# An LSTM over 256 steps on one core: transposing x and h in groups of 32 rows inside one loop, with a rearranged start

## The chip, the core and the metric

The kernel runs on one core of one Trainium2 chip. The metric is the device time of one execution in microseconds. The core's engines work side by side and meet through semaphores: TensorE (PE; its weight loads are listed apart as PEld), VectorE (DVE), ScalarE (ACT), GpSimd (POOL), and SyncE (SP), which here only issues DMAs.

## The reference

A one-layer LSTM with a residual connection: x has 8 sequences of 256 steps with 256 features, the hidden state has 256 elements, and the initial hidden state is `cond`. What is returned is x plus all hidden states.

```python
def _lstm(x, h0, Wx, Wh, b):                      # x (8,256,256), Wx, Wh (256,1024)
    xW = jnp.einsum('ntd,dk->ntk', x, Wx) + b
    def step(carry, xw_t):
        prev_h, prev_c = carry
        a = xw_t + prev_h @ Wh
        i, f, o = (sigmoid of the first three quarters of a)
        g = jnp.tanh(a[:, 3 * H:])
        next_c = f * prev_c + i * g
        next_h = o * jnp.tanh(next_c)
        return ((next_h, next_c), next_h)
    ...
return x + hs                                     # hs: h of every step
```

## The kernel before

All work hangs on the chain from one step's h to the next one's. h is kept transposed: 128 elements on the partitions, two halves (c=0 and c=1), and 8 columns, one for each sequence; the tile `h` holds four steps side by side. The gates of a step stand in PSUM (`gates_ps`). ACT first copies ("seeds") the precomputed projection x·Wx+b of that step there (L212), and PE adds h·Wh to it with 128 fp32 weight loads of 128x32 (`recur`, L366). It multiplies with all four kept steps where that gives a 32-column form, and only the columns of one step are read.

Within a step (PE: `step`, L371) PE begins with the products that need only h's half 0 as soon as `h_ready0` comes, then takes those with half 1 in the order F, I, G, O. ACT applies sigmoid (L228 the forget gate, L232 input and cell gate, L236 the output gate) and tanh (L240); DVE computes f·c (L282), the new c (L286) and the new h (L291, two halves). h's half 0 releases the next step on PE.

The projection of the next 16 steps is spread over the current 16: at the end of each step, PE does one eighth of one half of it (L403, a 128x128 fp32 matmul on a piece of Wx and `xT`). SP loads that piece, 64 KB, afresh from DRAM for each step (L153), and DVE evacuates a finished eighth after every odd step (L266).

In PE's program, two loops are nested: blocks of 16 steps, and in a block four turns of four steps. At the end of each block, PE transposes the block's 128 rows of h (`turn_h`, L358, from `hist`, which ACT filled every four steps at L221) and the 128 rows of x for the block after next (`turn_x`, L353). DVE then copies the transposed x to `xT` (L272) and adds x to the transposed h (L277). All of x for that addition is loaded into `y` at the start (L165 to L168). In each block, SP also loads 128 rows of x (L149, behind step 1) and stores 128 rows of the result (L183, behind step 6). Each of these transfers stands directly behind a piece of Wx in SP's order, so it is issued once that piece has been.

Before the loop: identity matrix (POOL, L193 and L195), loads, some matmuls on the identity without a result (L409, `warm_up`), the transposes of the first 18 steps of x, of `cond` and of b (L416 to L424), the projection of those 18 steps in one go (L435, two halves of Wx, eight PSUM regions), its evacuation by DVE in 16 instructions (L266), `turn_x`, the two seeds, and the loop. At the end the last group of h is turned by itself (L455), added (L347) and stored (L188).

## Time and profile before

| | us |
|---|---|
| median of 3 runs | 501.96 (501.51 to 502.37) |
| the profiled execution, its own time | 503.71 |
| its span on the core | 501.9 |
| PE busy | 484.4 (97%) |
| ACT busy | 355.3 (71%) |
| DVE busy | 306.3 (61%) |
| POOL busy | 0.7 (0%) |
| mean granted clock of PE | 0.983 |

The span runs from the first instruction to the last. Busy shares are means over the whole span; in this kernel, which repeats a short step 256 times, PE is busy all the time and yet is waited for by others and waits for them within each step. So the length of one step and what lengthens single steps are read from stretches of the timeline.

### The profile page before, as it was taken

Reading aid. Unit: us, or ns where it says so; the run is one execution under the profiler, and the core shown is the slowest. Engines: PE = TensorE matmul, PEld = TensorE weight load, DVE = VectorE, ACT = ScalarE, POOL = GpSimd, SP = SyncE. Lnnn points to the kernel's source line nnn. Section 1 sums busy time; section 2 is a strip of 40 time slices with the busy share of each in tenths; the row PEclk is TensorE's granted clock in tenths of the full one; section 3 lists DMA queues with packets and bytes.
Section 4 is the critical chain, followed back from the end, with each engine's and each line's share of the span. In section 5 each row is a group of like instructions: output and inputs, shape, how many; then the busy total and the mean of one; then the engine's idle time right before and its main releaser. Section 6 shows DMA issues by size and latency. Waiting matters only on the chain.

```text
span 501.9 us, 72823 instructions
## 1 busy us (share of the span) xinstructions
PE 484.4 (97%) x33419; PEld 423.1 (84%) x33419; DVE 306.3 (61%) x1733; ACT 355.3 (71%) x2625; POOL 0.7 (0%) x6
## 2 busy tenths in 40 slices
PE   7789999999999999999999999999999999999996
PEld 7678888888888888888888888888888888888885
DVE  3446666666666566666666666666666666666665
ACT  1357777776777777776777777777777777777774
POOL 0000000000000000000000000000000000000000
PEclk9769999999999999999999999999999999999999
DMA  8311111211111121111111111121111112111110
GB/s 271 116 40 36 44 44 37 58 38 44 48 48 48 32 58 38 48 48 43 47 38 47 46 44 48 39 56 38 43 48 47 47 33 57 37 46 48 42 47 23
DMA packets 44679, 25.82 MB, mean 51 GB/s; under 512 B 4972, under 2 KB 44124, under 8 KB 44636
## 3 DMA queue, kind: packets, MB, share of 16 engines
q1 hardware_dynamic: 44204, 23.85, 16.8%
q10 hardware_dynamic: 432, 1.57, 0.9%
q14 instruction: 38, 0.31, 0.2%
q8 instruction: 5, 0.08, 0.1%
HBM read 23.31 MB, written 2.10 MB: 51 GB/s over the span
## 4 chain that ended last, share of the span: by engine, by line
PE 89%; ACT 5%; issue 2%; DVE 1%; DMA 1%; SPq 0%; DVEq 0%
PE gates_ps L366 66%; PE proj_ps L403 20%; ACT scan L232 2%; DMA x_lead<-in_x_dram 1%; ACT f_gate L228 1%; DVE h L291 1%; ACT o_gate L236 1%; PE gates_ps L435 1%; ACT tanh_c L240 1%; PE turn_ps L353 1%; PE turn_ps L358 1%; ACT gates_ps L212 1%; DVE xproj L266 0%; PE gates_ps L409 0%; PE proj_ps L435 0%
## 5 line engine op out<-in xcount | busy, mean ns | idle before, releaser
L366 PEld LDWEIGHTS gates_ps<-h,wh 128*32 128x32 f32 x32768 | 327.2, 110 | 52.2 <-DVE h L291 35.8
L366 PE MATMUL gates_ps<-h,wh 128*32 128x32 f32 (+1 forms) x32768 | 355.8, 193 | 6.9 <-issue 3.2
L228 ACT ACTIVATE f_gate<-gates_ps 128x8 f32<-128x8 f32 x512 | 91.0, 178 | 107.0 <-PE gates_ps L366 105.5
L282 DVE TENSOR_TENSOR scan<-f_gate,states 128x8 f32<-128x8 f32 x512 | 81.7, 160 | 118.4 <-ACT f_gate L228 118.4
L403 PE MATMUL proj_ps<-xT,wx_piece 128*128 128x128 f32 x512 | 124.8, 326 | 2.0
L286 DVE TENSOR_TENSOR_SCAN states<-scan 128x24 f32<-128x24 f32 x512 | 106.4, 208 | 29.9 <-ACT scan L232 0.9
L240 ACT ACTIVATE tanh_c<-states 128x8 f32<-128x8 f32 x512 | 108.7, 212 | 0.1
L291 DVE TENSOR_TENSOR h<-o_gate,tanh_c 128x8 f32<-128x8 f32 x512 | 85.9, 168 | 31.9
L212 ACT COPY gates_ps<-xproj 128x48 f32<-128x48 f32 x508 | 101.5, 200 | 0.0
L232 ACT ACTIVATE scan<-gates_ps 128x16 f32<-128x16 f32 x512 | 98.7, 193 | 3.9
L403 PEld LDWEIGHTS proj_ps<-xT,wx_piece 128*128 128x128 f32 x512 | 76.8, 189 | 16.7 <-issue 0.8
L236 ACT ACTIVATE o_gate<-gates_ps 128x8 f32<-128x8 f32 x512 | 69.6, 170 | 0.1
L266 DVE TENSOR_SCALAR xproj<-proj_ps,bias 128x128 f32<-128x128 f32 x129 | 45.1, 350 | 0.9 <-PE proj_ps L403 0.6
L221 ACT COPY hist<-h 128x64 f32<-128x64 f32 x63 | 15.5, 246 | 14.1 <-DVE h L291 14.1
L212 ACT COPY gates_ps<-xproj_lead 128x48 f32<-128x48 f32 x4 | 0.8, 204 | 14.5 <-DVE xproj L266 14.5
L409 PE MATMUL gates_ps<-ident 128*128 128x128 f32 x32 | 7.0, 406 | 1.5 <-POOL ident L195 1.5
L353 PE MATMUL turn_ps<-ident,x_rows 128*128 128x128 f32 x34 | 6.5, 274 | 1.8 <-DVE xproj L266 1.8
L272 DVE COPY xT<-turn_ps 128x256 f32<-128x256 f32 x17 | 7.2, 425 | 1.0 <-PE turn_ps L353 0.3
L409 PEld LDWEIGHTS gates_ps<-ident 128*128 128x128 f32 x32 | 6.4, 307 | 1.5 <-POOL ident L195 1.5
L277 DVE TENSOR_TENSOR y<-turn_ps,y 128x256 f32<-128x256 f32 x16 | 6.7, 418 | 0.0
L358 PE MATMUL turn_ps<-ident,hist 128*128 128x128 f32 x32 | 6.1, 273 | 0.0
L353 PEld LDWEIGHTS turn_ps<-ident,x_rows 128*128 128x128 f32 x34 | 4.2, 141 | 2.0 <-DVE xproj L266 2.0
(45 smaller groups left out, 32.3 us busy)
## 6 DMA issues: line engine op xcount, KB each, us to landing
wx_piece<-in_L_cond_Wx_dram SPq DMA_DIRECT2D x256, 64.0 KB, 1.9
y<-in_x_dram SPq DMA_DIRECT2D x15, 128.0 KB
out_dram<-y SPq DMA_DIRECT2D x15, 128.0 KB
x_rows<-in_x_dram SPq DMA_DIRECT2D x14, 128.0 KB
wx<-in_L_cond_Wx_dram ACTq DMA_DIRECT2D x2, 512.0 KB, 4.1
wh<-in_L_cond_Wh_dram ACTq DMA_DIRECT2D x1, 512.0 KB, 6.5
wh<-in_L_cond_Wh_dram SPq DMA_DIRECT2D x1, 512.0 KB, 6.8
x_rows<-in_x_dram SPq DMA_DIRECT2D x3, 112.0 KB
```

The lines of the kernel that those rows point to most:

```text
L212: nc.scalar.copy(gates_ps[:, banks, 0:2 * W].rearrange("p r (g w) -> p r g w", w=W)[:, :, :, at:at + N], places[:, banks, :, :]).then_inc( ...
L228: nc.scalar.activation(f_gate[:, c:c + 1, :], preact(t, 2 * c, 1), ACT.Sigmoid).then_inc(f_ready[c], 1)
L232: nc.scalar.activation(i_and_g(c), preact(t, 2 * c + 1, 2), ACT.Sigmoid).then_inc(scan_ready[c], 1)
L236: return nc.scalar.activation(o_gate[:, c:c + 1, :], preact(t, 4 + c, 1), ACT.Sigmoid)
L240: return nc.scalar.activation(tanh_c[:, c, :], c_of(c), ACT.Tanh)
L266: return nc.vector.tensor_scalar(to[:, 0:steps, at:at + N], ps[:, start * N:(start + steps) * N].rearrange("p (t n) -> p t n", n=N), GAIN[ ...
L282: nc.vector.tensor_tensor(scan_add(c)[:, 2, :], f_gate[:, c, :], c_of(c), ALU.mult).then_inc(scan_ready[c], 1)
L286: nc.vector.tensor_tensor_scan(states[:, c, :], scan[:, c, 0, :], scan[:, c, 1, :], 0.0, ALU.mult, ALU.add).then_inc(c_ready[c], 1)
L291: nc.vector.tensor_tensor(h[:, c, t % KEPT, :], o_gate[:, c, :], tanh_c[:, c, :], ALU.mult).then_inc(h_ready[c], 1)
L353: last = nc.tensor.transpose(turn_ps[:, P * c:P * (c + 1)], x_rows[:, P * c:P * (c + 1)], ident[:, :])
L366: last = nc.tensor.matmul(gates_ps[cols * j:cols * (j + 1), bank, at:at + N * (z1 - z0)], wh[:, c, col:col + cols], h[:, c, z0:z1, :].rear ...
L403: last = nc.tensor.matmul(proj_ps[:, 0:P], wx_piece[z][:, :], xT[:, c, :], start=(c == 0), stop=(c == NC - 1), skip_group_check=True)
```

## The change

The two nested loops become one loop over groups of four steps, and all per-block work becomes per-group work on 32 rows:

- `turn_h` transposes the four steps in `h` itself (32 columns as weights, two instructions), between the O gates and the projection piece of the group's first step. `hist` and ACT's copies into it go. DVE's write of the new h waits at that step for `h_turned`, since it overwrites what is being turned. DVE's addition is of 32 rows per group, and so is the store.
- `turn_quad` transposes 32 rows of x behind the projection piece of the group's third step. ACT copies the result to a quarter of `xT_next` (`copy_quad`); once in 16 steps POOL copies `xT_next` to `xT`.
- PE's waits ahead of the projection piece (the piece's arrival, `xproj_ready`, `xT_ready`) are gathered by POOL, which gives one signal per step, `piece_go`, with a memset of one element (at a block's first step with that copy). The wait for `early_seeded` goes; `late_seeded` becomes `seeded`.
- SP loads 32 rows of y per group and no longer all of it at the start; each group has three transfers of 32 rows.
- At the start, x comes first on SP's queue, then half of Wx; b and `cond` come first on ACT's queue. ACT runs one sigmoid early. The first projection's eight regions are evacuated by DVE (four) and ACT (four), one instruction each, and `turn_x` stands after the first finished region. POOL zeroes the padded tiles. There are fewer warm-up matmuls.

```diff
-    KEPT = 4
-    TURNS = BLOCK // KEPT
-    W = KEPT * N
+    NBODY = T // BODY
+    QUAD = BODY * N
+    PER = BLOCK // BODY
+    W = QUAD
...
+        first_ps = [proj_ps, *(gates_ps[:, i, :] for i in range(BANKS)), turn_ps]
+        FIRST_ORDER = (NM - 1, *range(NM - 1))
+        BY_DVE, BY_ACT = FIRST_ORDER[0:NC * 2], FIRST_ORDER[NC * 2:NM]
...
+            def load_quad(g):
+                t0 = FIRST + BLOCK + BODY * g
+                t0, t1 = (t0, min(t0 + BODY, T)) if t0 < T else (T - BODY, T)
+                sp.dma_start(x_quad[0:(t1 - t0) * N, :], x_steps[t0:t1]).then_inc(x_quad_loaded, 16)
+            def load_y(w):
+                sp.dma_start(y[:, w, :], x_steps[BODY * w:BODY * (w + 1)]).then_inc(y_loaded[w % 4], 16)
+            def store_y(w):
+                sp.wait_ge(y_ready, w + 1)
+                sp.dma_start(out_steps[BODY * w:BODY * (w + 1)], y[:, w, :]).then_inc(y_stored, 16)
...
+            sp.dma_start(wx[:, 0, :], Wx[0:P, :]).then_inc(wx_loaded[0], 16)
+            sp.dma_start(x_rows[:, :], x_steps[FIRST:FIRST + BLOCK]).then_inc(x_rows_loaded, 16)
+            sp.dma_start(wh[:, 0, :], Wh[0:P, :]).then_inc(wh_loaded, 16)
+            for i in range(BODY):
                 load_piece(i)
...
+            load_quad(0)
+            load_y(0)
+            load_y(1)
+            for w in range(NBODY):
+                for s in range(BODY):
+                    t = BODY * w + s
+                    if t + BODY < T:
...
+                        load_piece(t + BODY)
+                    if s == 0 and w + 2 < NBODY:
+                        load_y(w + 2)
+                    if s == 2 and w > 0:
+                        store_y(w - 1)
+                    if s == 2 and w + 1 < NBODY:
+                        sp.wait_ge(x_turned, w + 3)
+                        load_quad(w + 1)
+            store_y(NBODY - 1)
+            sp.wait_ge(y_stored, 16 * NBODY)
...
+            for tile in (xproj_first, *xproj):
+                nc.gpsimd.memset(tile[:, :, :], 0.0).then_inc(pads_set, 1)
+            for w in range(NBODY):
+                for s in range(BODY):
+                    t = BODY * w + s
+                    if s == 2:
+                        pool.wait_ge(x_quad_loaded, 16 * (w + 1))
+                        if w > 0:
+                            pool.wait_ge(y_ready, w)
+                    if t % NC == 0:
+                        pool.wait_ge(xproj_ready, BLOCK + t)
+                    pool.wait_ge(piece_loaded[s], 16 * (w + 1))
+                    if t % BLOCK == 0:
+                        pool.wait_ge(x_copied, t + 1)
+                    if t % BLOCK == 0 and t > 0:
+                        pool.wait_ge(piece_done, NM + t)
+                        nc.gpsimd.tensor_copy(xT[:, :, :], xT_next[:, :, :]).then_inc(piece_go, 1)
+                    else:
+                        nc.gpsimd.memset(signal[:, t:t + 1], 0.0).then_inc(piece_go, 1)
...
         def _(act):
-            for c in range(NC):
-                act.dma_start(wx[:, c, :], Wx[P * c:P * (c + 1), :]).then_inc(wx_loaded[c], 16)
-            act.dma_start(wh[:, 0, :], Wh[0:P, :]).then_inc(wh_loaded, 16)
-            def seed(t, banks, done):
-                if t < LEAD:
+            act.dma_start(b_in[:, :], b.rearrange("(m p) -> m p", p=P)).then_inc(b_loaded, 16)
+            act.dma_start(cond_in[:, :], cond[:, :]).then_inc(cond_loaded, 16)
+            act.dma_start(wx[:, 1, :], Wx[P:2 * P, :]).then_inc(wx_loaded[1], 16)
+            act.dma_start(wh[:, 1, :], Wh[P:2 * P, :]).then_inc(wh_loaded, 16)
...
+            def copy_quad(w):
+                act.wait_ge(x_turned, w + 3)
+                nc.scalar.copy(xT_next[:, :, QUAD * (w % PER):QUAD * (w % PER + 1)],
+                               turn_ps[:, 0:NC * QUAD].rearrange("p (c r) -> p c r", c=NC)).then_inc(x_copied, BODY)
...
+            act.wait_ge(zeros_set, 1)
+            nc.scalar.activation(o_gate[:, :, :], states[:, :, 0:N], ACT.Sigmoid)
+            act.wait_ge(bias_set, 2)
+            act.wait_ge(pads_set, 3)
+            for m in BY_ACT:
+                q, c = divmod(m, NC)
+                at = N * PLACE[q, c]
+                act.wait_ge(piece_done, FIRST_ORDER.index(m) + 1)
+                nc.scalar.activation(xproj_first[:, :, at:at + N],
+                                     first_ps[m][:, 0:FIRST * N].rearrange("p (t n) -> p t n", n=N), ACT.Identity,
+                                     bias=bias[:, m:m + 1], scale=GAIN[q]).then_inc(xproj_ready, NC)
+            seed(0, early)
+            seed(0, late).then_inc(seeded, 1)
...
-                if t and t % KEPT == 0:
-                    keep_h(t // KEPT - 1)
+                if t % BODY == BODY - 1:
+                    copy_quad(t // BODY)
...
+            def add_x(w):
+                dve.wait_ge(y_loaded[w % 4], 16 * (w // 4 + 1))
+                dve.wait_ge(h_turned, NC * (w + 2))
+                nc.vector.tensor_tensor(y[:, w, :], turn_ps[0:QUAD, H_AT:H_AT + D], y[:, w, :], ALU.add).then_inc(y_ready, 1)
...
+                    if t % BODY == 0:
+                        dve.wait_ge(h_turned, NC * (t // BODY) + c + 1)
+                    nc.vector.tensor_tensor(h[:, c, t % BODY, :], o_gate[:, c, :], tanh_c[:, c, :], ALU.mult
                                             ).then_inc(h_ready[c], 1)
...
+            dve.wait_ge(x_turned, 2)
+            nc.vector.tensor_copy(xT[:, :, :].rearrange("p c r -> p (c r)"), turn_ps[:, H_AT:H_AT + NC * P]
+                                  ).then_inc(x_copied, 1)
...
+            dve.wait_ge(pads_set, 3)
+            for m in BY_DVE:
+                copy_proj(FIRST_ORDER.index(m) + 1, m, xproj_first, FIRST, first_ps[m], 0).then_inc(xproj_ready, NC)
...
+                    if s % BODY == 0 and (k or s):
+                        add_x(PER * k + s // BODY - 1)
+            add_x(NBODY - 1)
...
+                    last = nc.tensor.transpose(turn_ps[:, H_AT + P * c:H_AT + P * (c + 1)], x_rows[:, P * c:P * (c + 1)], ident[:, :])
+                last.then_inc(x_turned, 1)
+            def turn_quad():
+                for c in range(NC):
+                    last = nc.tensor.transpose(turn_ps[:, QUAD * c:QUAD * (c + 1)], x_quad[:, P * c:P * (c + 1)],
+                                               ident[0:QUAD, 0:QUAD])
                 last.then_inc(x_turned, 1)
...
-                    last = nc.tensor.transpose(turn_ps[:, H_AT + P * c:H_AT + P * (c + 1)],
-                                               hist[:, c, :, :].rearrange("p t n -> p (t n)"), ident[:, :])
-                last.then_inc(h_turned, 1)
-            def recur(c, q, to, z0=0, z1=KEPT, cols=U):
+                    nc.tensor.transpose(turn_ps[0:QUAD, H_AT + P * c:H_AT + P * (c + 1)],
+                                        h[:, c, :, :].rearrange("p t n -> p (t n)"), ident[:, :]).then_inc(h_turned, 1)
...
                 pe.wait_ge(h_ready[0], t + (s + 1))
-                pe.wait_ge(early_seeded, t + (s + 1))
...
+                if s == 0:
+                    turn_h()
                 c = s % NC
-                if c == 0:
-                    pe.wait_ge(xproj_ready, t + (BLOCK + s))
-                if s == 0:
-                    pe.wait_ge(xT_ready, t0 + 2 * BLOCK)
-                pe.wait_ge(piece_loaded[z], 4 * t + 16 * (s // KEPT + 1))
-                last = nc.tensor.matmul(proj_ps[:, 0:P], wx_piece[z][:, :], xT[:, c, :], start=(c == 0), stop=(c == NC - 1),
+                pe.wait_ge(piece_go, t + (s + 1))
+                last = nc.tensor.matmul(proj_ps[:, 0:P], wx_piece[s][:, :], xT[:, c, :], start=(c == 0), stop=(c == NC - 1),
                                         skip_group_check=True)
                 last.then_inc(piece_done, 1)
+                if s == 2:
+                    turn_quad()
...
-            warm_up(12)
+            warm_up(6)
...
-            warm_up(4)
...
+                for m in FIRST_ORDER:
                     last = nc.tensor.matmul(first_ps[m][:, 0:FIRST * N], wx[:, c, P * m:P * (m + 1)], xT_first[:, c, :],
                                             start=(c == 0), stop=(c == NC - 1), skip_group_check=True)
                     if c == NC - 1:
                         last.then_inc(piece_done, 1)
+                    if c == NC - 1 and m == NM - 1:
+                        pe.wait_ge(x_rows_loaded, 16)
+                        turn_x()
             pe.wait_ge(xproj_ready, BLOCK)
-            pe.wait_ge(x_rows_loaded, 16)
-            turn_x()
             pe.wait_ge(wh_scaled, 1)
-            with pe.Fori(0, T, BLOCK) as t0:
-                with pe.Fori(t0, t0 + BLOCK, BODY) as t:
-                    for s in range(BODY):
-                        step(t0, t, s)
-                pe.wait_ge(hist_ready, t0 + (BLOCK - KEPT))
-                turn_h()
-                pe.wait_ge(x_rows_loaded, t0 + 2 * BLOCK)
-                turn_x()
+            pe.wait_ge(seeded, 1)
```

How the order of instructions moves, in PE's program at the first of four steps, before (L366 the recurrent products, L403 the projection piece; REGISTER_ALU and ISA rows are waits and counts of PE's sequencer):

```order
L366 MATMUL gates_ps<-h,wh 32x24 x4
L366 MATMUL gates_ps<-h,wh 32x32 x4
L399 REGISTER_ALU
L401 REGISTER_ALU [waits xproj_ready]
L402 ISA [waits xT_ready]
L403 MATMUL proj_ps<-xT,wx_piece 128x128 [waits piece_loaded0]
L375 REGISTER_ALU
L366 MATMUL gates_ps<-h,wh 32x32 [waits early_seeded,h_ready0]
```

and after (L398 recurrent products, L391 the transposes of h, L433 the projection piece):

```order
L398 MATMUL gates_ps<-h,wh 32x8 x8
L398 MATMUL gates_ps<-h,wh 32x32 x8
L398 MATMUL gates_ps<-h,wh 32x24 x4
L398 MATMUL gates_ps<-h,wh 32x32 x4
L391 MATMUL turn_ps<-ident,h 32x128 x2
L433 MATMUL proj_ps<-xT,wx_piece 128x128 [waits piece_go]
L408 REGISTER_ALU
L398 MATMUL gates_ps<-h,wh 32x32 [waits h_ready0]
```

The two transposes stand ahead of the projection piece; three sequencer instructions and the wait for `early_seeded` are gone.

In PE's program at the end of a block of 16 steps before (L358 the transposes of h, L353 those of x, L443 and L444 the two loops):

```order
L403 MATMUL proj_ps<-xT,wx_piece 128x128 [waits piece_loaded3]
L444 ISA
L444 COMPARE_AND_BRANCH
L447 REGISTER_ALU
L358 MATMUL turn_ps<-ident,hist 128x128 [waits hist_ready]
L358 MATMUL turn_ps<-ident,hist 128x128
L449 REGISTER_ALU
L353 MATMUL turn_ps<-ident,x_rows 128x128 [waits x_rows_loaded]
L353 MATMUL turn_ps<-ident,x_rows 128x128
L443 REGISTER_ALU
L443 COMPARE_AND_BRANCH
```

and after, at the third step of every group of four (L385 the transposes of 32 rows of x):

```order
L398 MATMUL gates_ps<-h,wh 32x16 x4
L398 MATMUL gates_ps<-h,wh 32x32 x4
L433 MATMUL proj_ps<-xT,wx_piece 128x128 [waits piece_go]
L385 MATMUL turn_ps<-ident,x_quad 128x32 x2
L408 REGISTER_ALU
L398 MATMUL gates_ps<-h,wh 32x32 [waits h_ready0]
```

The four transposes between two blocks are gone, together with the inner loop; two short ones follow every third step's projection piece.

In SP's program, one block before (L153 pieces of Wx, L149 rows of x to be turned, L183 the store):

```order
L153 DMA wx_piece<-in_L_cond_Wx_dram 128x128 [waits piece_done] x11
L149 DMA x_rows<-in_x_dram 128x1x256 [waits x_turned]
L153 DMA wx_piece<-in_L_cond_Wx_dram 128x128 [waits piece_done] x5
L183 DMA out_dram<-y 16x8x256 [waits y_ready]
L153 DMA wx_piece<-in_L_cond_Wx_dram 128x128 [waits piece_done] x11
```

and one group after, of which a block has four (L171 pieces, L163 rows for the addition, L167 the store, L160 rows to be turned):

```order
L171 DMA wx_piece<-in_L_cond_Wx_dram 128x128 [waits piece_done] x2
L163 DMA y<-in_x_dram 32x1x256
L171 DMA wx_piece<-in_L_cond_Wx_dram 128x128 [waits piece_done] x2
L167 DMA out_dram<-y 4x8x256 [waits y_ready]
L160 DMA x_quad<-in_x_dram 32x1x256 [waits x_turned]
```

Two transfers of 128 rows per 16 steps have become three of 32 rows per four steps, two of them behind the third piece.

## Rows read from the trace of the kernel before

**Rows 1.** The page, part 4: share of the chain that ended last, by engine.
```profile
PE 89%; ACT 5%; issue 2%; DVE 1%; DMA 1%; SPq 0%; DVEq 0%
```
**Rows 2.** Timeline 250 to 262, steps: start us, us, engine, line, operation, count, [idle before].
```profile
252.20 1.26 PEld L366 LDWEIGHTS gates_ps<-h,wh 128*32 128x32 f32 x128 [0.19 <-DVE h L291]
...
253.50 0.30 PEld L403 LDWEIGHTS proj_ps<-xT,wx_piece 128*128 128x128 f32 x2
...
253.99 1.26 PEld L366 LDWEIGHTS gates_ps<-h,wh 128*32 128x32 f32 x128 [0.19 <-DVE h L291]
...
255.42 0.30 PEld L403 LDWEIGHTS proj_ps<-xT,wx_piece 128*128 128x128 f32 x2 [0.17 <-issue]
...
255.57 0.45 DVE L291 TENSOR_TENSOR h<-o_gate,tanh_c 128x8 f32<-128x8 f32 x2
...
255.84 1.26 PEld L366 LDWEIGHTS gates_ps<-h,wh 128*32 128x32 f32 x128
```
**Rows 3.** Chain of waits, end of a block (start, us, what); line L358 over the span.
```profile
261.22 0.22 PE turn_ps L358 x2
...
L358 PE MATMUL turn_ps<-ident,hist x32: 272/273/273, 54.0 to 497.2; 128*128 128x128 f32 x32
```
**Rows 4.** Timeline 234 to 241.2: the step with a 128-row load.
```profile
235.76 1.26 PEld L366 LDWEIGHTS gates_ps<-h,wh 128*32 128x32 f32 x128 [0.19 <-DVE h L291]
...
236.16 0.56 SPq L149 DMA_DIRECT2D x_rows<-in_x_dram  x1
...
237.64 1.26 PEld L366 LDWEIGHTS gates_ps<-h,wh 128*32 128x32 f32 x128 [0.28 <-DVE h L291]
```
**Rows 5.** Timeline 411 to 417: the same place with a 112-row load.
```profile
413.27 1.26 PEld L366 LDWEIGHTS gates_ps<-h,wh 128*32 128x32 f32 x128 [0.19 <-DVE h L291]
...
413.68 0.91 SPq L149 DMA_DIRECT2D x_rows<-in_x_dram  x1
...
415.07 1.26 PEld L366 LDWEIGHTS gates_ps<-h,wh 128*32 128x32 f32 x128 [0.19 <-DVE h L291]
```
**Rows 6.** Chain of waits, 0 to 30 us.
```profile
1.48 6.98 DMA x_lead<-in_x_dram
...
11.06 0.48 PE proj_ps L435 x2
...
16.03 0.26 PE turn_ps L435 x2
...
17.73 0.27 DVE xproj L266
...
18.79 1.36 PE gates_ps L366 x82
...
21.30 1.18 issue
```
**Rows 7.** Windows of five steps: us, PE, PEld, DVE, ACT, POOL busy, granted clock, DMA, GB/s.
```profile
20.39:34.04 13.65, 11.01 (x521) 9.39 (x520) 4.98 (x27) 6.07 (x43) 0.00 (x0) 0.50 0.12 34
34.04:42.99 8.95, 8.92 (x651) 7.84 (x652) 5.28 (x32) 6.66 (x51) 0.00 (x0) 1.00 0.12 35
```
**Rows 8.** Timeline 495 to 502: the end.
```profile
498.52 0.40 DVE L347 TENSOR_TENSOR y_last<-proj_ps,y_last 32x256 f32<-32x256 f32 x1
498.63 0.57 SPq L186 DMA_DIRECT2D out_dram<-y  x1
499.24 0.71 SPq L188 DMA_DIRECT2D out_dram<-y_last  x1
```
**Rows 9.** POOL by line: busy us, mean ns of one, idle before.
```profile
L195 POOL TENSOR_SCALAR_AFFINE_SELECT ident<-ident 128x128 f32<-128x128 f32 x1 | 0.3, 294 | 0.2 <-POOL ident L193 0.2
L193 POOL MEMSET ident<- 128x128 f32 x1 | 0.2, 205 | 0.3 <-POOLq L471 0.3
```
**Rows 10.** Timeline 0 to 20; and the page's part 5, ACT's copy of h.
```profile
18.37 1.28 ACT L228 ACT_TABLE_LOAD   x1
...
L221 ACT COPY hist<-h 128x64 f32<-128x64 f32 x63 | 15.5, 246 | 14.1 <-DVE h L291 14.1
```

More of the change, by code:

```diff
@@ L57, in lstm_residual_kernel @@
         wh = sb("wh", [P, NC, 4 * HID])
-        wx_piece = [sb(f"wx_piece{s}", [P, P]) for s in range(KEPT)]
+        wx_piece = [sb(f"wx_piece{s}", [P, P]) for s in range(BODY)]
         b_in = sb("b_in", [NM, P])
@@ L113, in lstm_residual_kernel @@
         x_rows_loaded = sem("x_rows_loaded")
-        y_loaded = sem("y_loaded")
-        piece_loaded = [sem(f"piece_loaded{s}") for s in range(KEPT)]
+        x_quad_loaded = sem("x_quad_loaded")
+        y_loaded = [sem(f"y_loaded{i}") for i in range(4)]
+        piece_loaded = [sem(f"piece_loaded{s}") for s in range(BODY)]
         y_stored = sem("y_stored")
@@ L215, in keep_h @@
-            def keep_h(group):
-                for c in range(NC):
-                    act.wait_ge(h_ready[c], KEPT * (group + 1) + 1)
-                if group % TURNS == TURNS - 1:
-                    act.wait_ge(h_turned, group // TURNS + 1)
-                at = KEPT * ((group + 1) % TURNS)
-                nc.scalar.copy(hist[:, :, at:at + KEPT, :].rearrange("p c t n -> p c (t n)"),
-                               h[:, :, :, :].rearrange("p c t n -> p c (t n)")).then_inc(hist_ready, KEPT)
+                return nc.scalar.copy(gates_ps[:, banks, 0:2 * W].rearrange("p r (g w) -> p r g w", w=W)[:, :, :, at:at + N],
+                                      places[:, banks, :, :])
@@ L257, in _ @@
                 if t + 1 < T:
[L258 removed]
+                    seed(t + 1, late).then_inc(seeded, 1)
         @block.vector
@@ L369, in recur, with step @@
                 return last
-            def step(t0, t, s):
-                z = s % KEPT
-                one = ((z - 1) % KEPT, (z - 1) % KEPT + 1)
+            def step(t, s):
+                z = (s - 1) % BODY
+                one = (z, z + 1)
                 pe.wait_ge(h_ready[0], t + (s + 1))
-                pe.wait_ge(early_seeded, t + (s + 1))
                 for q in (F, I, G):
@@ L438, in _ @@
                         last.then_inc(piece_done, 1)
+                    if c == NC - 1 and m == NM - 1:
+                        pe.wait_ge(x_rows_loaded, 16)
+                        turn_x()
             pe.wait_ge(xproj_ready, BLOCK)
-            pe.wait_ge(x_rows_loaded, 16)
-            turn_x()
             pe.wait_ge(wh_scaled, 1)
-            with pe.Fori(0, T, BLOCK) as t0:
-                with pe.Fori(t0, t0 + BLOCK, BODY) as t:
-                    for s in range(BODY):
-                        step(t0, t, s)
-                pe.wait_ge(hist_ready, t0 + (BLOCK - KEPT))
-                turn_h()
-                pe.wait_ge(x_rows_loaded, t0 + 2 * BLOCK)
-                turn_x()
+            pe.wait_ge(seeded, 1)
+            pe.wait_ge(x_copied, 1)
+            with pe.Fori(0, T, BODY) as t:
+                for s in range(BODY):
+                    step(t, s)
             for c in range(NC):
                 pe.wait_ge(h_ready[c], T + 1)
-            pe.wait_ge(xproj_ready, BLOCK * (NBLK + 1))
-            for c in range(NC):
-                last = nc.tensor.transpose(proj_ps[0:W, P * c:P * (c + 1)], h[:, c, :, :].rearrange("p t n -> p (t n)"),
-                                           ident[:, :])
-            last.then_inc(h_turned, 1)
+            pe.wait_ge(x_copied, T + 1)
+            turn_h()
 _INS = ['x', 'cond_1024', 'L0_cond_Wx', 'L0_cond_Wh', 'L0_cond_b']
```

123 lines of the change are left out of this document (30 added, 93 removed).

## The prediction, written before the changed kernel was timed

> **What bounds the kernel now.** I read the page's chain first: 89% of it is PE [rows 1]. That looks as if PE's throughput set the time. The timeline of single steps says otherwise. A plain step runs from one start of the recurrent weight loads to the next, 252.20 to 253.99, 1.79 us, and each such start has a row note that PE had sat idle 0.19 for DVE's h [rows 2]. So the round trip PE, ACT, DVE and back to PE sets the step, and PE has little to spare: in a plain step the projection piece starts at 253.50, 1.30 into the step, and the next step 0.49 behind it; in the step that starts at 253.99 PE reaches the piece only at 255.42, 1.43 in, and the next step starts 0.42 behind that, with no idle time noted [rows 2]. So 0.42 is what the piece itself needs, PE's slack in a plain step is 0.49 - 0.42 = 0.07, and that first step of a group costs 255.84 - 253.99 - 1.79 = 0.06.
>
> Next, the length of a block. The transposes of h run from 54.0 to 497.2, 32 of them, two per block: 15 blocks in 443.2, 29.55 each [rows 3]. Sixteen plain steps are 16 x 1.79 = 28.64 (28.67 by the unrounded 1.792). The excess is 0.87 to 0.91; I use 0.88. Where it lies: four first steps at 0.06, 0.24; the step in which SP issues a 128-row load, 235.76 to 237.64, 1.88, is 0.09 too long [rows 4], and the store behind step 6, of the same size and place, is taken as alike, together 0.18; the rest, 0.46, is the end of the block, where the two pairs of transposes take 0.22 each [rows 3].
>
> Before the loop 18.79 us pass [rows 6], and the loop's first five steps take 13.65 where the next five take 8.95, at a granted clock of 0.50 (the 1.2 GHz level) against 1.00 (2.4 GHz) [rows 7]. Behind the last h there are about 4 us.
>
> Sums are made against the profiled execution: 503.71, with its span of 501.9. The median of the runs is 501.96, 1.75 less; the same difference in us is applied to it.
>
> **The loop, part by part.** Removed per block: 0.46 at the block end, 0.18 from the two large transfers, 0.24 of the first steps' sequencer work. That all of it goes is what the new order says; what comes in its place decides.
>
> (a) `turn_h`, four times a block. Two transposes of the pace of [rows 3], 0.11 each, stand ahead of the piece. PE: the piece starts at 1.30 + 0.22 = 1.52, the next step 0.42 later at 1.94, 0.15 over 1.79. It is less by what loading 32 columns of weights in place of 128 saves, at most about 0.08 of the piece's own start (0.30 for two loads against two passes at 0.11). DVE: h's write starts at 255.57, 1.58 into its step [rows 2], and now must wait for the first transpose, which starts at 1.30 and lasts 0.27 [rows 3], or 0.11 later if nothing hides its weight load (put at the pace of one transpose): 1.57 to 1.68, and some hundredths for the semaphore. That is a delay of 0.02 to 0.20. Both paths run side by side, so the later counts: bounds 0.03 and 0.21, and I take 0.12, near the PE path, since that is the one with a row for the same sequence.
>
> (b) `turn_quad`, four times a block, behind the piece: two weight loads and 32 columns each. Bounds: nothing, if they fit into the slack of 0.07, and two whole transposes less the slack, 0.22 - 0.07 = 0.15. With a quarter of the columns, 0.03 to 0.06 each, I take 0.04. ACT's copy of it is of the size of the copy that goes (128x64, 0.246 [rows 10]) and, like that one, stands where ACT waits for PE's first gates: nothing.
>
> (c) The waits through POOL. The signal of a step needs an event or two and a memset: 0.21 for 128 columns at most, after idle gaps of 0.2 to 0.3 behind another engine [rows 9]. What it waits for last comes, at the even steps, from DVE's evacuation, which begins in the first tenths of the step; the sum is near 1.0, before the 1.30 at which PE asks. Nothing; were it late, PE would be late with the piece alone, and 0.07 of that would still be free. Lower bound a gain of 0.02 per step where two sequencer waits are gone; those 0.24 are already counted.
>
> (d) SP: three transfers of 32 rows per group instead of two of 128 per block. Evidence that small ones cost nothing: a 112-row load in the same place, issued 0.41 into its step like the large one, leaves the step at 415.07 - 413.27 = 1.80 and its own issue lasts 0.91 against 0.56 [rows 4, 5]. The final 32-row store issues in 0.71 [rows 8]: by that it belongs to the slow-issued sort. I take nothing; the other end is rival A.
>
> Sum per block: 4 x (0.12 + 0.04) = 0.64, plus 0.10 for what I do not see (the loop's branch at every fourth step stays), against 0.88: -0.14, and over 16 blocks -2.2. By the low ends (0.03, 0, 0) it is 0.12 - 0.88 = -0.76, -12; by the high ones (0.21, 0.15, 0.10) 1.54 - 0.88 = +0.66, +10.6.
>
> **The start.** x's last rows are issued at 1.48 and land 6.98 later, at 8.46 [rows 6], among 2 MB of weights that two queues issue at once. In the new order only x and two small loads go ahead. Bounds: nothing, if all transfers are served evenly, and -3.3, a landing at half of the wait; but the projection needs Wx behind it. I take -2.4. The evacuation by DVE alone ends at 17.73 + 0.27 = 18.00, 1.71 after the last projection matmul at 16.03 + 0.26 [rows 6]; with two engines, one instruction each is left at that point, some 0.45: -1.25, and `turn_x` inside the projection adds 0.22 [rows 3]: -1.03. The second table load, 1.28 at 18.37 [rows 10], delays the first gate by about 0.3, and goes: -0.3. Against that stands the clock: with fewer warm-up matmuls more of the projection or of the first steps may fall into 0.50; five steps at that level cost 4.7 more [rows 7], of which a part, 1.18 at 21.30, is issue and no clock [rows 6]. I take +0.5, bounds 0 and +1.6. POOL's new memsets of the pads end well ahead of the evacuation: 6400 columns at (0.205 - 0.1) / 127 each are 5.3 us, started near 2. Sum -3.2, bounds 0 and -5.
>
> **The end.** The last addition ends at 498.92 and its store is issued only at 499.24, behind the block's store (498.63, 0.57 long) [rows 8]. Now there is one addition, behind one pair of transposes: 498.5. Gain 0.7, bounds 0.4 and 1.0.
>
> Sum: -2.2 - 3.2 - 0.7 = -6.1. The profiled execution comes to 497.6, the median to 501.96 - 6.1 = 495.9.
>
> **Rivals.**
> A, slower: each second transfer of a step delays the O gates as the 128-row load does [rows 4], by 0.09, since a 32-row transfer is the same strided form. Eight of them in a block (the load of y and the store; the third is issued later in its step) add 0.72, so the block has 1.46 against 0.88: +9.3 in the loop, -3.9 outside it, 507.4. It decides from 6.1 / 128 = 0.048 per transfer on. For it: both large ones do so. Against: [rows 5, 8]. Chance 0.12.
> B: `turn_h` at its high end, by DVE's wait: 4 x (0.20 + 0.04) + 0.10 = 1.06 per block, +2.9 in the loop: 501.96 + 2.9 - 3.9 = 501.0 at the worst, 498 in its middle (loop +0). For it: the write of h is the last link of the round trip, and the first transpose ends about when the write starts. Chance 0.22, with 498.
> C: POOL's copy to `xT`, once a block, holds up DVE. No row shows the two together; the nearest is 0.29 for a 128x128 select [rows 9], twice that for 256 columns. If DVE stands still for as much at its f·c or its new c, up to 0.4 a block is lost, 3 to 6 us: 499 to 502. Chance 0.07.
> By the Trainium skill, "SBUF — State Buffer", section "Who interferes with whom", GpSimd's ports are DVE's second pair, held exclusively; DVE's f·c reads two SBUF tensors, so C is what that rule asks for. In this trace POOL is done before DVE's loop begins, and no run here shows it yet.
> D: the start gains half, since the clock stands longer at 0.50: -1.6 instead of -3.2, 497.5; with Wx late as well, 499. Chance 0.12.
>
> **How the numbers follow.** The forecast has 0.47, with its own range 492 to 498. The range for 8 in 10 reaches down to 490 (the loop's low end counted by half) and up to 502.5, which takes in B, C and D and leaves out A. What a measurement of this kernel can tell from no change is 0.2%, 1.0 us. Faster: all of the forecast, nearly all of D, most of B and half of C, 0.80. Same: 0.07. Slower: A and the tail of B, 0.13.
>
> **What would show it.** The step that holds `turn_h` should last 1.89 to 1.95, its neighbours 1.79, the step with `turn_quad` 1.80 to 1.85; a block about 29.4. The steps in which a 32-row transfer is issued should have their O gates on time; if they last 1.88, A holds. If h's write in a group's first step is released by `h_turned` and not by ACT, B's path is the one that counts. The loop should begin near 16. PE waiting at its piece for `piece_go` would prove (c) wrong.

## The result and the profile after

The changed kernel takes 530.63 us in the median of 4 runs (529.72 to 531.23), the one before 502.16 in the same comparison: a ratio of 1.056 (1.053 to 1.059). The forecast was 495.9 (490 to 502.5), faster. It is 28.5 us slower, far outside the range and on the other side.

The page of the changed kernel, parts 1, 4 and 5 (busy us, share, instructions; shares of the chain that ended last; then busy us, mean ns of one | idle before), beside [rows 1]:

```profile
PE 513.6 (97%) x33597; PEld 448.6 (85%) x33597; DVE 307.2 (58%) x1747; ACT 352.4 (67%) x2630; POOL 24.8 (5%) x265
...
PE 95%; DMA 1%; issue 1%; ACT 1%; DVE 0%; SPq 0%; ACTq 0%; DVEq 0%
PE gates_ps L398 70%; PE proj_ps L433 17%; PE turn_ps L391 4%; PE turn_ps L385 3%; DMA wx<-in_L_cond_Wx_dram 1%; PE gates_ps L466 1%; DVE h L328 0%; ACT o_gate L262 0%; ACT scan L258 0%; PE turn_ps L466 0%; ACT f_gate L254 0%; ACT xproj_first L277 0%; ACT gates_ps L242 0%; SPq L175 0%; PE proj_ps L466 0%
...
L391 PE MATMUL turn_ps<-ident,h 128*32 128x128 f32 x130 | 25.8, 280 | 0.3 <-DVE h L328 0.3
...
L385 PE MATMUL turn_ps<-ident,x_quad 32*128 32x32 f32 x128 | 19.7, 234 | 0.0
...
L223 POOL COPY xT<-xT_next 128x256 f32<-128x256 f32 x15 | 6.0, 401 | 55.4 <-DVE xproj L304 55.4
```

The two kinds of transposes now hold 4% and 3% of the chain, 37 us of the span of 527.6 and more than the whole loss. That is no price of theirs: large transposes stood in the chain before too, and the 87% of the recurrent products and the projection pieces don't show what made single steps longer. What each part costs has to come from single steps, and from runs that move parts or leave them out.

By the starts of the recurrent loads, the first step of the profiled execution begins at 16.26 (before: 18.76) and the last one at 522.03 (before: 495.51). From step 16 on a whole block takes 31.35 us where it took 29.56. The end, from the last h to the last instruction, takes 3.57 against 4.34. So 29.0 us are lost in 255 steps, 2.5 gained at the start and 0.8 at the end; the sum is the 25.7 between the two spans.

Six steps of the changed kernel, from its timeline (start us, us, engine, line, operation, count, [idle before]), to be read against [rows 2]:

```profile
273.36 1.31 PEld L398 LDWEIGHTS gates_ps<-h,wh 128*32 128x32 f32 x128 [0.16 <-DVE h L328]
...
274.71 0.12 PEld L391 LDWEIGHTS turn_ps<-ident,h 128*32 128x32 f32 x2
...
274.84 0.30 PEld L433 LDWEIGHTS proj_ps<-xT,wx_piece 128*128 128x128 f32 x2
...
275.32 1.26 PEld L398 LDWEIGHTS gates_ps<-h,wh 128*32 128x32 f32 x128 [0.19 <-DVE h L328]
...
275.73 0.65 SPq L163 DMA_DIRECT2D y<-in_x_dram  x1
...
276.71 0.46 ACT L262 ACTIVATE o_gate<-gates_ps 128x8 f32<-128x8 f32 x2
...
277.12 1.37 PEld L398 LDWEIGHTS gates_ps<-h,wh 128*32 128x32 f32 x128 [0.19 <-DVE h L328]
...
278.53 0.30 PEld L433 LDWEIGHTS proj_ps<-xT,wx_piece 128*128 128x128 f32 x2
...
278.95 0.20 PEld L385 LDWEIGHTS turn_ps<-ident,x_quad 32*128 32x128 f32 x2
...
279.19 1.45 PEld L398 LDWEIGHTS gates_ps<-h,wh 128*32 128x32 f32 x128
...
279.43 0.65 SPq L167 DMA_DIRECT2D out_dram<-y  x1
...
280.12 0.65 SPq L160 DMA_DIRECT2D x_quad<-in_x_dram  x1
...
280.55 0.19 ACT L258 ACTIVATE scan<-gates_ps 128x16 f32<-128x16 f32 x1 [0.22 <-PE gates_ps L398]
...
281.15 1.30 PEld L398 LDWEIGHTS gates_ps<-h,wh 128*32 128x32 f32 x128 [0.17 <-DVE h L328]
...
283.11 1.66 PEld L398 LDWEIGHTS gates_ps<-h,wh 128*32 128x32 f32 x128 [0.19 <-DVE h L328]
...
283.35 0.17 DVE L328 TENSOR_TENSOR h<-o_gate,tanh_c 128x8 f32<-128x8 f32 x1 [0.30 <-ACT tanh_c L266]
...
285.26 0.35 PEld L398 LDWEIGHTS gates_ps<-h,wh 128*32 128x32 f32 x32 [0.16 <-DVE h L328]
```

The four steps from 273.36 take 1.96, 1.80, 2.07 and 1.96 where a plain step takes 1.79; the sixth, from 283.11, takes 2.15. What the reader is to see: in the third step `turn_quad` is followed by loads with no idle time noted, so PE is the limit there. In the second step, ACT's two O gates, 0.26 long together in an undisturbed step, take 0.46, since PE's second signal comes late behind SP's load of y; that delays h's second half and makes the third step late at its start. In the fourth step ACT waits 0.22 for PE behind SP's store. And DVE's write of h's second half at 283.35, the fifth step's, comes 0.3 after all it waits for, and so holds up the sixth.

Medians over all blocks, from the semaphore events in the trace, in us from a step's start: in the second step PE's last O-gate signal comes at 1.634 and not 1.443; in the fourth the last input-and-cell-gate signal at 1.334 and not 1.125. In the kernel before, behind its 128-row load, the first O-gate signal came at 1.425 and not 1.284. The issues end at 1.055, 0.89 and 0.96 of their steps: signals due 0.24 to 0.39 behind that end are late by 0.14 to 0.21, while signals due 0.16 or less behind it, and one due 0.23 behind the load of y, are on time. In the second step the projection piece behind the late signal starts on time, 1.305 into the step; in the fourth, with more products in line, it starts at 1.49, so there PE's work is held up too. This gives [rows 5] another reading: the 112-row load's issue is longer and ends at 1.28 to 1.32. The last O-gate signal is due 0.13 to 0.16 behind that and the piece's 0.5 behind it, and both are on time.

### The profile page after: what moved, and what is told of

Same layout as the page of the kernel before. It is cut to its first block, busy times and chain, and to the rows that moved or that the text cites. A ratio compares the mean times of both kernels' runs of the same rounds, so it can differ in the third digit from the quotient of the medians.

```text
span 527.6 us, 73310 instructions
## 1 busy us (share of the span) xinstructions
PE 513.6 (97%) x33597; PEld 448.6 (85%) x33597; DVE 307.2 (58%) x1747; ACT 352.4 (67%) x2630; POOL 24.8 (5%) x265
## 4 chain that ended last, share of the span: by engine, by line
PE 95%; DMA 1%; issue 1%; ACT 1%; DVE 0%; SPq 0%; ACTq 0%; DVEq 0%
PE gates_ps L398 70%; PE proj_ps L433 17%; PE turn_ps L391 4%; PE turn_ps L385 3%; DMA wx<-in_L_cond_Wx_dram 1%; PE gates_ps L466 1%; DVE h L328 0%; ACT o_gate L262 0%; ACT scan L258 0%; PE turn_ps L466 0%; ACT f_gate L254 0%; ACT xproj_first L277 0%; ACT gates_ps L242 0%; SPq L175 0%; PE proj_ps L466 0%
## 5 line engine op out<-in xcount | busy, mean ns | idle before, releaser
L398 PEld LDWEIGHTS gates_ps<-h,wh 128*32 128x32 f32 x32768 | 341.9, 110 | 50.1 <-DVE h L328 33.8
L398 PE MATMUL gates_ps<-h,wh 128*32 128x32 f32 (+1 forms) x32768 | 377.5, 193 | 6.4 <-issue 3.6
L433 PE MATMUL proj_ps<-xT,wx_piece 128*128 128x128 f32 x512 | 119.3, 315 | 0.0
L433 PEld LDWEIGHTS proj_ps<-xT,wx_piece 128*128 128x128 f32 x512 | 77.1, 190 | 9.6
L225 POOL MEMSET signal<- 1x1 f32 x241 | 14.9, 88 | 439.9 <-DVE xproj L304 423.9
L311 DVE TENSOR_TENSOR y<-turn_ps,y 32x256 f32<-32x256 f32 x64 | 26.2, 409 | 0.3 <-PE turn_ps L391 0.3
L391 PE MATMUL turn_ps<-ident,h 128*32 128x128 f32 x130 | 25.8, 280 | 0.3 <-DVE h L328 0.3
L247 ACT COPY xT_next<-turn_ps 128x64 f32<-128x64 f32 x64 | 13.6, 212 | 13.2 <-PE turn_ps L385 13.2
L385 PE MATMUL turn_ps<-ident,x_quad 32*128 32x32 f32 x128 | 19.7, 234 | 0.0
L385 PEld LDWEIGHTS turn_ps<-ident,x_quad 32*128 32x128 f32 x128 | 12.6, 136 | 7.8 <-issue 0.2
L391 PEld LDWEIGHTS turn_ps<-ident,h 128*32 128x32 f32 x130 | 7.4, 96 | 3.1 <-DVE h L328 0.5
L223 POOL COPY xT<-xT_next 128x256 f32<-128x256 f32 x15 | 6.0, 401 | 55.4 <-DVE xproj L304 55.4
```

The costliest lines, as they stand in the source:

```text
L385: last = nc.tensor.transpose(turn_ps[:, QUAD * c:QUAD * (c + 1)], x_quad[:, P * c:P * (c + 1)], ident[0:QUAD, 0:QUAD])
L391: nc.tensor.transpose(turn_ps[0:QUAD, H_AT + P * c:H_AT + P * (c + 1)], h[:, c, :, :].rearrange("p t n -> p (t n)"), ident[:, :]).then_inc ...
L398: last = nc.tensor.matmul(gates_ps[cols * j:cols * (j + 1), bank, at:at + N * (z1 - z0)], wh[:, c, col:col + cols], h[:, c, z0:z1, :].rear ...
L433: last = nc.tensor.matmul(proj_ps[:, 0:P], wx_piece[s][:, :], xT[:, c, :], start=(c == 0), stop=(c == NC - 1), skip_group_check=True)
```

## The experiments

Each kernel was compared with the kernel before on the same chip (502.9 to 503.9 there). The changed kernel stood beside a kernel before of 502.16, so a difference to its 530.63 is good to 1 or 2 us; its ratio is the firmer figure. Step times are medians in the profiled execution.

**Move the load of y** (theory: phase; rival: traffic).

```diff
                     if s == 0 and w + 2 < NBODY:
+                        sp.wait_ge(ig_done[1], t + 2)
                         load_y(w + 2)
```

> The changed kernel, but SP waits for the second input-and-cell-gate signal (ig_done1) of the step before it issues the load of y, so the issue moves from 0.41 to about 1.15 us into its step. Theory P (phase): an arrival of a PE signal that falls about 0.25 to 0.45 us behind the end of such an issue comes 0.14 to 0.21 late; moved there, nothing of PE's is due in that stretch. In every second step of a group the last O-gate signal comes at 1.44 again and not at 1.63, the third step is shorter by 0.105 (2.06 to 1.96), the step behind the stall of DVE by about 0.2: 48 x 0.105 + 16 x 0.2 = 8 us less, 522.5. Rival T (traffic): the transfer itself, wherever it starts, takes the time from PE: the delay moves to another signal and the time stays within 2 us of 530.6.

521.56 us, 1.037 (1.033 to 1.041) of before, 9.1 less than the changed kernel (9.7 by the ratios). The last O-gate signal of the second step is back at 1.443, the third step at 1.958, the sixth at 1.974.

**Move all three transfers.** The store waits in the same way; the load of `x_quad` goes to `s == 3` with that wait.

> The changed kernel with all three transfers of a group moved: the load of y as in the run before, the store to the same place in the fourth step, the load of the 32 rows to be turned to the same place in the next group's first step. Theory P: the fourth step falls from 1.955 to about 1.80 as well, 64 x 0.155 = 10 us, so some 18 us less in all, 512 to 513. Rival T: the same number of transfers, no more than 2 us of difference from 530.6.

510.24 us, 1.015 (1.011 to 1.018): 20.4 less (21.0 by the ratios). No signal of PE's is late any more behind a transfer; the fourth step is 1.795. SP's rows are as many and as long as before, only later in their steps, here 1.15 into each (timeline of this run):

```profile
264.44 1.26 PEld L401 LDWEIGHTS gates_ps<-h,wh 128*32 128x32 f32 x128 [0.19 <-DVE h L331]
...
265.59 0.65 SPq L163 DMA_DIRECT2D y<-in_x_dram  x1
...
266.24 1.26 PEld L401 LDWEIGHTS gates_ps<-h,wh 128*32 128x32 f32 x128 [0.19 <-DVE h L331]
...
268.20 1.26 PEld L401 LDWEIGHTS gates_ps<-h,wh 128*32 128x32 f32 x128
...
269.34 0.65 SPq L167 DMA_DIRECT2D out_dram<-y  x1
```

The traffic rival falls. 1.29 of the 2.68 us by which a block exceeds 16 plain steps belonged to the place of the transfers. The store and the load of `x_quad` were moved together; that the fourth step's delay is the store's is read from the times: its issue ends at 0.89, ahead of the late signal, and the other's only at 1.58, behind it.

**Shift DVE's program.**

```diff
+            for i in range(7):
+                nc.vector.memset(idle[:, i:i + 1], 0.0)
             nc.vector.memset(states[:, :, :], 0.0).then_inc(zeros_set, 1)
```

> The changed kernel with seven memsets of one element ahead of DVE's program. In the changed kernel DVE stands still for 0.33 at every 128th instruction from the same phase on, always the write of h's second half in the fifth of 16 steps. Theory F (instruction supply: DVE's program crosses a boundary of 128 instructions there): the stall moves seven instructions back, to the product f*c of that step, which waits 0.3 for ACT anyway; the fifth step's h comes on time, the sixth step falls from 2.15 to 1.80 (with its successor longer by 0.1, since the load of y then meets the O gates as elsewhere): 16 x 0.25 = 4 us less, 526.6. Rival: the stall belongs to that write (its wait for two signals, the addition behind it): the sixth step stays at 2.15 and the time at 530.6.

526.67 us, 1.046 (1.043 to 1.050), 4.0 less, as expected (4.9 by the ratios; in the profiles a block is 0.31 shorter, 5 us in all). The sixth step is 1.794. The write of h in the fifth step stands right behind its releaser again, though it waits for the same two signals as before (timeline of this run: both halves of h as one row with no idle time noted, the sixth step at 250.24, the seventh at 252.03):

```profile
250.02 0.33 DVE L329 TENSOR_TENSOR h<-o_gate,tanh_c 128x8 f32<-128x8 f32 x2
...
250.24 1.26 PEld L401 LDWEIGHTS gates_ps<-h,wh 128*32 128x32 f32 x128 [0.19 <-DVE h L329]
...
252.03 1.38 PEld L401 LDWEIGHTS gates_ps<-h,wh 128*32 128x32 f32 x128 [0.19 <-DVE h L329]
```

**The kernel before with its two transfers moved** (the same wait ahead of L149 and of L180 and L183).

> The kernel before, with its 128-row load and its store of each block moved by the same wait for ig_done1. Theory P: the third and the eighth step of a block fall from 1.875 and 1.89 to 1.79, 0.18 a block, 2.8 us less: 499.3. Rival T: the delay moves with the transfer, 502.2.

501.67 us, 0.9958 (0.9937 to 0.9978), or 2.1 us less (1.1 to 3.2): theory P is inside, rival T outside. The third and eighth steps are 1.794 and 1.795:

```profile
262.08 1.26 PEld L369 LDWEIGHTS gates_ps<-h,wh 128*32 128x32 f32 x128 [0.19 <-DVE h L294]
...
262.11 0.33 SPq L153 DMA_DIRECT2D wx_piece<-in_L_cond_Wx_dram  x1
...
263.26 0.56 SPq L149 DMA_DIRECT2D x_rows<-in_x_dram  x1
...
263.87 1.26 PEld L369 LDWEIGHTS gates_ps<-h,wh 128*32 128x32 f32 x128 [0.19 <-DVE h L294]
```

Beside [rows 4], the same load with the same issue of 0.56 now costs nothing.

**Leave out `turn_quad`** (on top of the moved transfers).

```diff
-                if s == 2:
-                    turn_quad()
+                if s == 2:
+                    last.then_inc(x_turned, 1)     # last: recur(0, O, 1)
```

> The run with all three transfers moved (510.2), but PE doesn't transpose the 32 rows of x at all; the signal is given by the last O-gate product with h's half 0, and ACT copies what stands in PSUM, so from step 34 on the projection is of wrong rows. Theory: the third step of a group lasts 1.96 for these two transposes alone: it falls to 1.79, 64 x 0.166 = 10.6 us less, 499.6. Rival: a part of it belongs to what else hangs on the third step (the piece's signal, which waits there for three more events, and ACT's copy): the step stays above 1.85.

One run, 500.76 us. The third step is 1.792, so all 0.166 belonged to the two transposes.

**`turn_quad` ahead of the piece.**

```diff
-                if s == 2:
+                if s == 3:                         # now ahead of the piece
                     turn_quad()
```

> The run with all three transfers moved (510.2), with the two transposes of x ahead of the fourth step's projection piece instead of behind the third's (ACT's copy moves to the next group's first step, and PE waits for that copy ahead of the O gates there). Theory L (position): behind the piece they begin only with the piece's second load done, 0.31 behind it, and stand in the way of the next step's loads; ahead of it they run in the time in which the piece waits for its own weights: the fourth step lasts 1.83 to 1.87, the third 1.79, 64 x 0.1 = 6 us less, 504. Rival W (work): 0.236 of PE wherever they stand, less a slack of 0.07: 1.96 in the fourth step, 510.

510.48 us, 1.014 (1.011 to 1.018), no change: the fourth step is 1.958 now and the third 1.792. My theory of the position fell; the rival holds. Timeline:

```profile
269.36 1.26 PEld L402 LDWEIGHTS gates_ps<-h,wh 128*32 128x32 f32 x128 [0.19 <-DVE h L332]
...
270.67 0.20 PEld L389 LDWEIGHTS turn_ps<-ident,x_quad 32*128 32x128 f32 x2
...
270.90 0.30 PEld L441 LDWEIGHTS proj_ps<-xT,wx_piece 128*128 128x128 f32 x2
...
271.32 0.18 PEld L402 LDWEIGHTS gates_ps<-h,wh 128*32 128x32 f32 x11
```

The piece starts 1.54 into the step instead of 1.30, so the two small transposes take 0.24, no less than two large ones (0.22, [rows 3]); from the piece to the next step it is 0.42, the least that it needs.

**`turn_h` on other data.**

```diff
-                                        h[:, c, :, :].rearrange("p t n -> p (t n)"), ident[:, :]).then_inc(h_turned, 1)
+                                        ident[:, 0:QUAD], ident[:, :]).then_inc(h_turned, 1)
...
-                    if t % BODY == 0:
-                        dve.wait_ge(h_turned, NC * (t // BODY) + c + 1)
```

> The run with all three transfers moved (510.2), but the group's two transposes of h take 32 columns of the identity in place of h, so that DVE's write of h needs not wait for them (what is added to x is wrong). PE's work is the same. By the changed kernel's trace, the first step is 1.917 because h's first half is written at 1.70 to 1.875, released by the transposes; PE alone, whose piece starts at 1.43 there, could go on at 1.43 + 0.42 = 1.85. Theory: 1.85, 64 x 0.065 = 4 us less, 506. Rival 1: PE's work sets it, 1.917 stays. Rival 2: the wait is all of it, 1.79, 8 us less.

One run, 504.89 us. The first step is 1.852 as worked out, h's first half on time at 1.752 (timeline: a first step at 262.05, its piece 1.43 in, the next step 0.42 behind that with no idle time noted):

```profile
262.05 1.26 PEld L398 LDWEIGHTS gates_ps<-h,wh 128*32 128x32 f32 x128 [0.19 <-DVE h L328]
...
263.48 0.30 PEld L433 LDWEIGHTS proj_ps<-xT,wx_piece 128*128 128x128 f32 x2
...
263.63 0.45 DVE L328 TENSOR_TENSOR h<-o_gate,tanh_c 128x8 f32<-128x8 f32 x2
...
263.90 1.26 PEld L398 LDWEIGHTS gates_ps<-h,wh 128*32 128x32 f32 x128
```

So of the 0.125 that `turn_h` costs, PE's work alone is 0.06, and DVE's wait, with the instructions that it takes, makes it 0.125. DVE's program is shorter by these instructions, 120 a block in place of 128, and its stall at the fifth step is gone here too.

**The kernel before with POOL's signal.** `piece_go` and POOL's loop as in the change, PE's three waits ahead of L403 replaced.

> The kernel before, with the waits ahead of the projection piece gathered by POOL into one signal, as in the changed kernel, and nothing else. Theory: PE's three sequencer instructions at the first step of a group go, the four first steps of a block fall from 1.82 to 1.88 to 1.79 or 1.80: 0.2 to 0.25 a block, 3 to 4 us less, 499 to 500 by a kernel before of 502 to 503. Rival: POOL's signal comes after 1.30 in the even steps and the time rises.

501.04 us, 0.9954 (0.9931 to 0.9978). The first steps of the groups inside a block are 1.793 to 1.796, the block's first 1.813.

**The kernel before with the moved transfers, POOL's signal and the changed start.**

> The kernel before with three things: its two transfers of a block moved (alone 0.9958 of before), POOL's single signal ahead of the projection piece (alone 0.9954), and the changed kernel's start. If the first two are independent (one shortens the third and eighth step, the other the first of each four) they give 0.9912, and the start 1 to 2.5 us more: 0.986 to 0.989 of before, some 496 to 498. Rival: the start gives nothing in the median, 0.991.

497.59 us, 0.9888 (0.9860 to 0.9917): it beats both kernels. Every step but the block's last (2.27) and its first (1.81) is 1.79 to 1.80.

**The kernel before with the changed start alone.**

> The kernel before with the changed kernel's start alone (x first, half of Wx behind it, an early sigmoid, the first projection evacuated by two engines, x turned inside it, fewer warm-up matmuls). The loop begins at 15.8 to 18.2 us in the profiles with this start and at 16.5 to 18.8 in those with the old one, so the profiles alone leave open what it gives. Theory: 1 to 2.5 us less, 0.995 to 0.998 of before. Rival: nothing, within 0.2%.

501.30 us, 0.9964 (0.9942 to 0.9985): 0.36% of 502.92 is 1.8 us, by the interval 0.8 to 2.9.

**The load of y with plain rows.**

```diff
-                sp.dma_start(y[:, w, :], x_steps[BODY * w:BODY * (w + 1)]).then_inc(y_loaded[w % 4], 16)
+                sp.dma_start(y[:, w, :], x[w % N, QUAD * (w // N):QUAD * (w // N + 1), :]).then_inc(y_loaded[w % 4], 16)
```

> The changed kernel, but each load of y takes 32 rows that lie one behind the other in DRAM (of one sequence) in place of four steps of eight sequences, so that wrong rows of x are added; place and size are the same. Theory S (pattern): the pieces of Wx, one in each step, are issued in 0.33 us and delay nothing, the row-wise ones in 0.65 delay; with plain rows the issue is about as short as a piece's and no signal of PE's in the second step of a group is late: the third step falls by 0.105. Rival E (every second issue in a step): the delay stays with it, at an earlier signal if the issue ends earlier (1.13 for an end near 0.75).

One run, 520.98 us. No signal in the second step is late, with the load in the same place:

```profile
271.75 1.26 PEld L398 LDWEIGHTS gates_ps<-h,wh 128*32 128x32 f32 x128 [0.19 <-DVE h L328]
...
272.16 0.43 SPq L163 DMA_DIRECT2D y<-in_x_dram  x1
...
273.13 0.26 ACT L262 ACTIVATE o_gate<-gates_ps 128x8 f32<-128x8 f32 x2
...
273.54 0.16 PEld L398 LDWEIGHTS gates_ps<-h,wh 128*32 128x32 f32 x8 [0.19 <-DVE h L328]
```

The issue ends 0.84 into the step, near the store's, which ends at 0.91 here and whose delay in the fourth step is still there; a signal is due 0.28 behind the load's end, at 1.125, and is on time. So it is neither the size nor the second place behind a piece but the pattern, four steps of eight sequences. With the pattern the issue became shorter (0.43 against 0.65); the two were not separated.

**All transfers moved and DVE shifted.**

> The changed kernel with all three transfers moved (510.2) and the seven memsets ahead of DVE's program. The stall of 0.33 at each 128th instruction moves to the f*c product of the fifth step: the sixth step falls from 1.974 to 1.795, 15 x 0.18 = 2.7 us less, 507.5. What then is left above the kernel before are the transposes: four times (0.125 + 0.166) a block. Rival: the stall hits there as well, 510.

507.86 us, 1.009 (1.006 to 1.012). The sixth step is 1.794, the first and third of each group 1.92 and 1.96, all others 1.79 to 1.80: the transposes, 4 x (0.125 + 0.166) = 1.16 a block, are nearly all of the 1.21 that is left.

## Why the prediction was wrong, point by point

What a block takes beyond 16 plain steps (28.67), from the profiles: before 0.89, after 2.68. Predicted after: 0.74, of which 0.10 for what was not seen.

| part | predicted | measured | by |
|---|---|---|---|
| 32-row transfers (d) | 0 | 1.29 | all moved: 31.35 to 30.06 |
| `turn_quad` (b) | 0.16 | 0.66 | 4 x 0.166, left out |
| `turn_h` (a) | 0.48 | 0.50 | 4 x 0.125, transfers moved |
| DVE's stall | not seen | 0.18 | moved and shifted: 30.06 to 29.88 |

The four parts add up to 2.63 of the 2.68.

- (d) is the step that failed most, and with it the sum: the transfers, put at nothing, cost 1.29 a block, some 20 us in all. "Small ones cost nothing" rested on [rows 5], where size and phase both differ from [rows 4]; I took the difference for size. Moved by phase alone, the full 128-row load costs nothing either; that the longer issue of [rows 5] pushed the disturbed stretch past the O gates fits this, though no run moved that load. Rival A had the right mechanism with a chance of 0.12 and a price of 0.09 per transfer for two of three. The load of y cost 0.105, and that in the step behind its own, so the sign set for A (1.88 in the step of the issue) looked at the wrong step; the store of the fourth step cost 0.165, with an issue that begins and ends earlier in its step.
- (b) was outside its own upper bound (0.15 a step). I scaled with the columns that are multiplied; but the weight loads of two 32-row transposes are as wide, 128 columns, as those of large ones, and last about as long (0.136 in the changed kernel, 0.141 for 128 rows in the one before), and 0.24 of PE less the slack of 0.07 is the 0.166. `turn_h`, with 32 columns of weights (0.096 a load), delays the piece by only 0.125. That the cost goes with the columns of weights fits both; no run varied them alone. By 0.24 against 0.22, turning x in quarters costs PE about four times what turning it at once does.
- (a) was right in size, and both paths were there. But I took PE's path for the later one; DVE's was (1.917 against 1.852). PE's path is 0.06, half of what I took for it, so that 0.12 met the 0.125 is luck. In the changed kernel itself the first step shows 0.165: with plain rows for y, or all transfers moved, its start is no longer late by 0.04.
- (c) was right: POOL's signal costs nothing; with all transfers moved it comes 0.98 us into a step at the latest in the medians, ahead of the 1.30 at which PE asks. But the 0.24 a block that the sum takes as gone with PE's waits was too much: alone in the kernel before the signal gains 0.46%, 2.3 us (1.1 to 3.5), and a block is 0.20 shorter, where 0.24 are 3.8 us.
- Rival C does not show: the step with POOL's copy (401 ns, once a block) is as long as the other first steps (1.917 each, transfers moved). The two do meet there, as in this block's first step (timeline of the run with all transfers moved):

```profile
292.56 1.26 PEld L401 LDWEIGHTS gates_ps<-h,wh 128*32 128x32 f32 x128 [0.19 <-DVE h L331]
...
293.12 0.40 POOL L226 COPY xT<-xT_next 128x256 f32<-128x256 f32 x1 [3.49 <-DVE xproj L307]
...
293.38 0.17 DVE L319 TENSOR_TENSOR scan<-f_gate,states 128x8 f32<-128x8 f32 x1 [0.32 <-ACT f_gate L257]
```

  DVE's first f·c begins before the copy ends, and in the median it begins at 0.814 and lasts 0.172, as in the first steps without a copy. The wait that C expected is not seen.
- DVE's stall was in no term. It cost 0.31 a block in the changed kernel (5 us by the profiles, 4.0 by the times) and 0.18 once the transfers were moved: with y's load in its first place the stall pushes PE's signals into the stretch that this load disturbs.
- The start was oversized: 1.8 us alone against 3.2, and the term is mostly x's landing (-2.4). In the medians of the profiles with the new start and the old, x is turned 1.7 earlier, but the first projection begins only 1.1 earlier (9.73 against 10.86); in the changed kernel's chain it waits for Wx:

```profile
2.30 6.72 DMA wx<-in_L_cond_Wx_dram
...
9.16 0.82 PE turn_ps L466 x2
```

  The evacuation behind the projection went as forecast: 0.58 in place of 1.72, a gain of 1.14 against the 1.25 of that term. POOL's memsets have 4800 columns and not 6400, and end at 5.6; nothing hangs on it. The loop begins between 15.76 and 18.20 in eleven profiles with the new start and between 16.45 and 18.76 in three with the old one, so one profile of each can't tell. The end was right, 0.78 against 0.7.

## What to carry to other kernels

In a loop that is bound by one round trip, ask of a stretch without a delay whether it was small or only at another time; two rows that differ in size and in phase prove nothing about size. A transposition cut into quarters is not a quarter of the work each, and in a loop whose PE slack is 0.07 a step every such piece is paid at once. Move the change's parts apart before judging it: here a signal relay, a later issue and a new start were worth 1.1% without the part that gave the change its name.

## What the runs showed of the hardware

- A DMA issued by SP that takes its rows step by step from eight sequences (issue 0.56 to 0.65 us for 32 or 128 rows) makes PE signals due some 0.22 to 0.39 us behind its issue's end late by 0.14 to 0.21; the same bytes as plain rows (0.43) don't, in one run, nor do the pieces of Wx (0.33): in the last four steps, which load no piece, the signals come at the same times. Only the place was moved and the pattern changed; by what path a transfer reaches PE stays open.
- DVE stands still for 0.33 us at every 128th of its instructions in the changed kernel, where a block has 128 of them and the stall meets the same write each time; seven instructions more ahead of it moved it out of the way. In the sixth step of every block the trace has an 8192-byte packet on an instruction queue, but it starts 0.4 to 0.9 us after the stall has ended, so it is not what DVE waited for. That the stall belongs to the supply of instructions is read from the count of 128, and was not shown by itself. By the Trainium skill, "Runtime: NRT & Kernel Launch", section "Instruction fetch mechanics", an engine's instructions come in blocks of 256 (16 KiB), ahead of need. The four packets of 16384 bytes on a second instruction queue, all by 28.4 us and taken here as PE's, agree; DVE's period of 128 does not. In the kernel before, with 115 a block, one such stall is seen in the whole run (0.40 us, at 391.5), at the same place in the count of 128.
